# Relative attention: position scores over near keys with two key arrays, and queries masked by head parity before they are copied

### What does this kernel compute?

```python
# 32 sequences, t = 255, 8 heads of hd = 16, MAX_REL = 68
dist = jnp.clip(r[None, :] - r[:, None], -MAX_REL, MAX_REL)
rk2, rv2 = rel_k[dist + MAX_REL], rel_v[dist + MAX_REL]
attn1 = jnp.einsum('bhqd,bhkd->bhqk', rq, rk)
attn2 = jnp.einsum('bhqd,qkd->bhqk', rq, rk2)
attn = jax.nn.softmax((attn1 + attn2) * (1.0 / math.sqrt(c)), axis=-1)
w1 = jnp.einsum('bhqk,bhkd->bhqd', attn, rv)
w2 = jnp.einsum('bhqk,qkd->bhqd', attn, rv2)
```

### Which lines change?

The position scores of a block cover only the keys near enough to have a row of their own (near_keys). The far keys' term is part of the content scores instead: the keys are kept twice, once with the first and once with the last row of rel_k added to the bias, and each content matmul takes, for each half of the keys, the array of the side that fits (keys_for). The key table is kept twice as well, less its first or its last column, so that the near keys' position scores correct what the content has added; where a block's near keys lie on both sides of the cut, its position scores are split in two (near_parts). Apart from this the queries are masked by head parity over all partitions, high and low part, into q_hl, and then copied by pairs of heads into q_head; before, the copies were masked one by one.

```diff
+def near_keys(blk):
+    return max(0, BQ * blk - MAX_REL + 1), min(L, BQ * blk + BQ + MAX_REL - 1)
+
+def near_parts(blk):
+    lo, hi = near_keys(blk)
+    cut = (0, P, P, T)[blk // UB]
+    return [(end, a, b) for end, a, b in ((0, lo, min(cut, hi)), (1, max(cut, lo), hi)) if a < b]
...
+        def keys_for(k, u):
+            if u == 0:
+                return k[:, 1, :]
+            if u == NU - 1:
+                return k[:, 0, :]
+            return k[:].rearrange("p e (s c) -> p (e s) c", c=P)[:, 0:4:3, :]
...
-                                             k_p[r][kk][:],
+                                             keys_for(k_p[r][kk], u),
...
+                    if b == 0 and u == 0:
+                        pe.wait_ge(tables_made, 3)
                     for k in range(2):
-                        for f in range(2):
-                            n = 2 * f + k
-                            for c in range(4):
-                                off = KOFF - BQ * (UB * u + n) - QUAD * c
-                                last = nc.tensor.matmul(
-                                    s_ps[u % 2][32 * c:32 * c + 32, n, 0:L],
-                                    q_pos[r][64 * f:64 * f + 64, 8 * u + 4 * k + c].rearrange("p h i -> p (h i)"),
-                                    ktab[64 * f:64 * f + 64, off:off + L], start=False, stop=True,
-                                    skip_group_check=True)
+                        for part in range(len(near_parts(UB * u))):
+                            for f in range(2):
+                                n = 2 * f + k
+                                end, lo, hi = near_parts(UB * u + n)[part]
+                                for c in range(4):
+                                    off = KOFF - BQ * (UB * u + n) - QUAD * c
+                                    last = nc.tensor.matmul(
+                                        s_ps[u % 2][32 * c:32 * c + 32, n, lo:hi],
+                                        q_pos[r][64 * f:64 * f + 64, 8 * u + 4 * k + c].rearrange("p h i -> p (h i)"),
+                                        ktab_end[end][64 * f:64 * f + 64, off + lo:off + hi], start=False, stop=True,
+                                        skip_group_check=True)
...
-                    nc.scalar.activation(k_p[r][0][:], pa, ACT.Identity, bias=bk_sb[:]).then_inc(kh_ready, 1)
+                    for end in range(2):
+                        last = nc.scalar.activation(k_p[r][0][:, end], pa, ACT.Identity, bias=bk_end[:, end:end + 1])
+                    last.then_inc(kh_ready, 1)
...
-                    nc.scalar.activation(qT_h[:], pa, ACT.Identity, bias=bq_sb[:], scale=SCALE)
+                    for odd in range(2):
+                        nc.scalar.activation(q_hl[:, 0, odd], pa, ACT.Identity, bias=q_bias[:, odd:odd + 1],
+                                             scale=q_scale[:, odd:odd + 1])
                     nc.scalar.activation(qT[:], pa, ACT.Identity, bias=bq_sb[:], scale=SCALE).then_inc(q_ready, 1)
...
-                        for odd in range(2):
-                            last = nc.scalar.activation(of_head(q_head[r][0], k, odd), of_pair(qT, k), ACT.Copy,
-                                                        scale=mask2[32 * k:32 * k + 32, odd:odd + 1])
-                        last.then_inc(qh_ready, 1)
+                        nc.scalar.activation(of_heads(q_head[r][0], k), of_pair(0, k).bitcast(FP32), ACT.Copy)\
+                            .then_inc(qh_ready, 1)
...
-                    nc.vector.scalar_tensor_tensor(k_p[r][1][:], pa, bk_sb[:], k_p[r][0][:].bitcast(FP32),
-                                                   ALU.add, ALU.subtract).then_inc(kl_ready, 1)
+                    for end in range(2):
+                        last = nc.vector.scalar_tensor_tensor(k_p[r][1][:, end], pa, bk_end[:, end:end + 1],
+                                                              k_p[r][0][:, end].bitcast(FP32), ALU.add, ALU.subtract)
+                    last.then_inc(kl_ready, 1)
...
-                    nc.vector.tensor_tensor(qT_l[:], qT[:], qT_h[:].bitcast(FP32), ALU.subtract).then_inc(rest_ready, 1)
+                    for odd in range(2):
+                        last = nc.vector.scalar_tensor_tensor(q_hl[:, 1, odd], qT[:], mask2[:, odd:odd + 1],
+                                                              q_hl[:, 0, odd].bitcast(FP32), ALU.mult, ALU.subtract)
+                    last.then_inc(rest_ready, 1)
...
                     for k in pairs:
-                        part, n = slice(32 * k, 32 * k + 32), [32, T // QUAD, 2, QUAD]
-                        nc.vector.tensor_tensor(
-                            q_head[r][1][part, :, 2 * k:2 * k + 2, :], of_pair(qT_l, k).unsqueeze(2).to_broadcast(n),
-                            mask2[part].unsqueeze(1).unsqueeze(3).to_broadcast(n), ALU.mult).then_inc(ql_ready, 1)
+                        nc.vector.tensor_copy(of_heads(q_head[r][1], k), of_pair(1, k).bitcast(FP32)).then_inc(ql_ready, 1)
...
                     weights.wait(dve)
+                    nc.vector.tensor_scalar(q_scale[:], mask2[:], SCALE, None, ALU.mult).then_inc(set_up, 1)
+                    nc.vector.tensor_scalar(q_bias[:], mask2[:], bq_sb[:, 0:1], None, ALU.mult).then_inc(set_up, 1)
+                    nc.vector.tensor_scalar(bk_end[:], kends_sb[:], bk_sb[:, 0:1], None, ALU.add).then_inc(tables_made, 1)
+                    for end, at in ((0, 0), (1, KWIN - 1)):
+                        nc.vector.tensor_scalar(ktab_end[end][:], ktab[:], ktab[:, at:at + 1], None, ALU.subtract)\
+                            .then_inc(tables_made, 1)
```

More of the change, by code:

```diff
@@ L1452, in attention_weights @@
         "sw1": ([P, P], w["sw1"]), "sw3": ([P, P], w["sw3"]), "sw2": ([P, D], w["sw2"]),
+        "key_ends": ([P, 2], w["rel_kends"]),
         "key_table": ([P, KWIN], w["rel_ktab"]), "value_table": ([P, VWIN, HD], w["rel_vtab"])})
@@ L1466, in relative_attention @@
         x, xT, qT = m.sb("x", [P, 2, D]), m.sb("xT", [P, T]), m.sb("qT", [P, T])
-        k_p = [[m.sb(f"k{r}_{k}", [P, T], FP32R) for k in "hl"] for r in range(2)]
         v = [m.sb(f"v{r}", [P, 2, 2, H, VC]) for r in range(2)]
@@ L1471, in relative_attention @@
         eT = [m.sb(f"eT{s}", [P, 2, NBLK // 2, P]) for s in range(2)]
-        qT_h, qT_l = m.sb("qT_h", [P, T], FP32R), m.sb("qT_l", [P, T])
+        q_hl = m.sb("q_hl", [P, 2, 2, T], FP32R)
+        q_scale, q_bias, set_up = m.sb("q_scale", [P, 2]), m.sb("q_bias", [P, 2]), m.sem("set_up")
         q_rep = m.sb("q_rep", [P, H, T // 2])
@@ L1552, in relative_attention @@
         spread_n, var_n, root_n, newton_n = (m.sb(n, [P, REST]) for n in "spread_n var_n root_n newton_n".split())
+        k_p = [[m.sb(f"k{r}_{k}", [P, 2, T], FP32R) for k in "hl"] for r in range(2)]
+        ktab_end = [m.sb(f"ktab_end{k}", [P, KWIN]) for k in range(2)]
+        bk_end, kends_sb, tables_made = m.sb("bk_end", [P, 2]), weights.sb["key_ends"], m.sem("tables_made")
         y_in = [m.sem(f"y_in{c}") for c in range(NCH)]
@@ L1577, in run, with of_heads, of_pair @@
             tail()
[L1579 to L1583, removed]
+        def of_heads(q, k):
+            return q[32 * k:32 * k + 32, :, 2 * k:2 * k + 2, :]
+        def of_pair(part, k):
+            return q_hl[32 * k:32 * k + 32, part].rearrange("p o (g i) -> p g o i", i=QUAD)
+        def keys_for(k, u):
[4 more added lines that the diff above has]
+            return k[:].rearrange("p e (s c) -> p (e s) c", c=P)[:, 0:4:3, :]
         def ahead(b, u, n):
@@ L1968, in read_k @@
                         act.wait_ge(s_done, NU * (b - 1))
-                    nc.scalar.activation(k_p[r][0][:], pa, ACT.Identity, bias=bk_sb[:]).then_inc(kh_ready, 1)
+                    if b == 0:
+                        act.wait_ge(tables_made, 1)
+                    for end in range(2):
+                        last = nc.scalar.activation(k_p[r][0][:, end], pa, ACT.Identity, bias=bk_end[:, end:end + 1])
+                    last.then_inc(kh_ready, 1)
                 def read_q(b):
@@ L1975, in read_q @@
                         act.wait_ge(rest_ready, b)
-                    nc.scalar.activation(qT_h[:], pa, ACT.Identity, bias=bq_sb[:], scale=SCALE)
+                        act.wait_ge(qh_ready, 4 * b)
+                    else:
+                        act.wait_ge(set_up, 2)
+                    for odd in range(2):
+                        nc.scalar.activation(q_hl[:, 0, odd], pa, ACT.Identity, bias=q_bias[:, odd:odd + 1],
+                                             scale=q_scale[:, odd:odd + 1])
                     nc.scalar.activation(qT[:], pa, ACT.Identity, bias=bq_sb[:], scale=SCALE).then_inc(q_ready, 1)
@@ L2290, in keys_remainder @@
                         dve.wait_ge(s_done, NU * (b - 1))
-                    nc.vector.scalar_tensor_tensor(k_p[r][1][:], pa, bk_sb[:], k_p[r][0][:].bitcast(FP32),
-                                                   ALU.add, ALU.subtract).then_inc(kl_ready, 1)
```

(14 more changed lines are left out.)

### Where does the old version spend its time?

How to read it: one execution, slowest core, us unless ns; L and a number is a source line. 1 busy time by engine, 2 the same in 40 slices (tenths; PEclk the granted TensorE clock), 3 DMA queues, 4 the chain that set the end, 5 groups by cost and what they waited for, 6 DMA issues and landing times. The chain is left out here.

```text
span 1942.1 us, 59178 instructions
## 1 busy us (share of the span) xinstructions
PE 1714.1 (88%) x21927; PEld 1415.5 (73%) x21927; DVE 1400.2 (72%) x3278; ACT 943.5 (49%) x2369; POOL 907.3 (47%) x1742
## 2 busy tenths in 40 slices
PE   5999999999979983997899999999999999767740
PEld 4888888888857773997688888888888888544420
DVE  6777777777758874766877888788888887643324
ACT  2111111111128761775667777777777776323320
POOL 3333333333302665666132455455555555547771
PEclk9999999999989985999899999999999999878775
DMA  8900000000031002223333333333333433345537
GB/s 298 161 0 0 0 0 0 0 0 0 0 121 64 25 30 60 68 72 111 82 58 63 75 78 78 76 74 84 81 75 78 81 78 79 91 132 154 156 95 269
DMA packets 312955, 147.80 MB, mean 76 GB/s; under 512 B 205142, under 2 KB 291572, under 8 KB 312308
## 3 DMA queue, kind: packets, MB, share of 16 engines
q1 hardware_dynamic: 300164, 118.58, 26.2%
q0 software_dynamic: 12544, 25.91, 4.1%
HBM read 72.23 MB, written 73.37 MB: 75 GB/s over the span
## 5 line engine op out<-in xcount | busy, mean ns | idle before, releaser
L2188 POOL DMA_INDIRECT x_slots<-rel_x,rel_at x128 | 127.5, 996 | 210.6 <-PE rel_s_ps L1735 186.2
L2336 DVE TENSOR_REDUCE rel_neg_max<-rel_s_ps 128x4 f32<-128x1020 f32 x128 | 156.0, 1219 | 74.0 <-PE rel_s_ps L1735 73.0
L535 PE MATMUL tok_main_ps<-tok_w_h,tok_feat_h 128*128 128x512 f32 x512 | 204.9, 400 | 0.8 <-DVE tok_feat_low L99 0.8
L1995 ACT ACTIVATE rel_e<-rel_s_ps,rel_neg_max 128x255 f32<-128x255 f32 x512 | 200.5, 480 | 9.2 <-DVE rel_neg_max L2336 6.2
L535 PE MATMUL tok_main_ps<-tok_w_h,tok_feat_l 128*128 128x512 f32 x512 | 200.3, 391 | 0.0
L535 PE MATMUL tok_main_ps<-tok_w_l,tok_feat_h 128*128 128x512 f32 x512 | 200.1, 391 | 0.0
L84 POOL TENSOR_TENSOR tok_q_pre<-tok_v_q,tok_v 128x128 f32 (+1 forms) x32 | 39.0, 1219 | 309.7 <-DVE tok_q L274 295.1
L1719 PE MATMUL rel_s_ps<-rel_k_h,rel_q_head_h 128*128 128x256 f32 x512 | 155.5, 304 | 0.0
L1756 PEld LDWEIGHTS rel_t_ps<-all_k_ident,rel_e 128*128 128x128 f32 x1024 | 110.3, 141 | 55.0 <-issue 53.6
L294 DVE TENSOR_TENSOR tok_prod<-tok_main_ps,tok_v 128x1024 f32<-128x1024 f32 x64 | 78.4, 1224 | 97.0 <-PE tok_main_ps L540 97.0
L1719 PE MATMUL rel_s_ps<-rel_k_h,rel_q_head_l 128*128 128x256 f32 x512 | 145.3, 284 | 0.0
(11 more groups left out here) (411 smaller groups left out, 4783.7 us busy)
## 6 DMA issues: line engine op xcount, KB each, us to landing
rel_q_rep<-q_rows SPq DMA_DIRECT2D x256, 64.0 KB
o_rows<-rel_rv SPq DMA_DIRECT2D x256, 64.0 KB
x_slots<-early_zeros SPq DMA_DIRECT2D x16, 520.0 KB, 6.5
exp_x<-x_slots SPq DMA_DIRECT2D x32, 260.0 KB, 3.0
y_rows<-early_zeros SPq DMA_DIRECT2D x16, 512.0 KB, 6.5
final_y<-y_rows SPq DMA_DIRECT2D x16, 512.0 KB, 10.4
exp_x<-x_slots SPq DMA_DIRECT2D x72, 65.0 KB, 1.9
q_rows<-rel_qT SPq DMA_DIRECT2D x64, 64.0 KB, 1.9
```

The source lines that it names most:

```text
L535: nc.tensor.matmul(main_ps[s][:, cols], feat[fk][:, s, j, :], w_p[wk][:, j, cols], start=(j == 0 and (fk, wk) == (0, 0)), stop=False)
L1995: last = nc.scalar.activation(e[u % 2][:, n, 0:L], s_ps[u % 2][:, n, 0:L], ACT.Exp, bias=neg_max[u % 2][:, n:n + 1])
L2188: nc.gpsimd.indirect_dma_start(x1_slots[:], bass.IndirectOffsetOnAxis(ap=at[n][:, k, t:t + 1], axis=0), x1[n][:, t, k, :], None).then_inc( ...
L2336: nc.vector.tensor_reduce(neg_max[u % 2][:], s_ps[u % 2][:, :, 0:L], AX.X, ALU.max, negate=True)\
```

### What were the times without the change?

| | before |
|---|---|
| median of 3 runs | 1942.84 us (1941.9 to 1945.61) |
| profiled execution, own time | 1943.96 us |
| its span | 1942.1 us |
| TensorE busy | 1714.1 us (88%) |
| VectorE busy | 1400.2 us (72%) |
| ScalarE busy | 943.5 us (49%) |
| GpSimd busy | 907.3 us (47%) |

### What was expected?

TensorE was taken to bound the relative-attention stage. 46 us saved on position scores, against 6 us of new wait for the key remainder, gave minus 40 us: 1903 us, range 1884 to 1924.

### Faster or slower?

New time over old: 1.0135, so slower.

The changed kernel takes 1967.35 us (1965.96 to 1970.64) where the kernel before takes 1941.49 us: the ratio is 1.0135, 95% interval 1.0121 to 1.0148. It is 26 us slower, and the prediction had it 40 us faster. The whole loss lies in the relative-attention stage: the first position scores start at 939.3 us before and 939.8 us after, the last turn_e at 1666.0 and 1689.8 us, and the two profiled executions differ by 22 us.

What follows compares the result with a forecast made beforehand.

Steps and rivals of the forecast that it cites:

- The columns taken away save 46 us of TensorE time: Position scores in the relative-attention stage: fewer columns save 1.26 to 1.66 us per sequence, 40 to 53 us, say 46.
- Twice the instructions cost nothing beyond their pace: Split position scores of slots 1 and 2: at 14.4 ns per instruction 0.92 us a slot, by columns 0.72 us.
- TensorE sets the pace, so what it loses shortens the stage: Relative-attention stage: TensorE busy all the window, VectorE 83%, ScalarE 75%; its savings shorten the stage until another engine's wait.
- ScalarE's added reads are off its path: ScalarE in the relative-attention stage: four masked copies for eight, plus two reads, off the path; no time put down.
- The query projection waits longer for the doubled key remainder, 6 us: VectorE's key remainder (475 ns), done twice before the query projection: 0.2 us of new wait per sequence, 6 us.
- The way to a slower time: a price for each instruction instead of each column: Position matmuls: slots 0 and 3 save nothing, 1 and 2 double, plus 65 us, near 2008 us; chance of slower 0.06.

### Why was the prediction wrong?

The main cause of the loss is the split. It adds 128 instructions to each sequence's stream on TensorE, 4,096 in all, in the part where they already run closest together. The trace shows instruction loads of 16,384 bytes, 256 instructions each, and more often than before TensorE now reaches the end of such a block while the next is still being loaded. Cutting the same matmuls in two in the kernel before, at the same columns and results, made it 27 us slower (1967.8 against 1940.9 us), with late block starts (the time by which first instructions of blocks come late) of 24 us where they made 4 us. Undoing the split in the changed kernel, at the price of leaving out one side's far-key correction, made it 36 us faster (1931.6 us), of which 15 us are scores that are shorter in themselves; late block starts fell from 26 to 7 us. The second cause is the order of ScalarE's three reads of the query product, where there were two: the key and query changes alone, with the position scores of before (the far keys' term is then wrong), cost 16 us, and putting the plain read and read_rv, ScalarE's read of the value positions, ahead of the two masked reads left 3 to 4 us of it (ratio 1.0020).

Step by step:

- *The columns taken away save 46 us of TensorE time.* The mechanism was right, the size was not. A slot that is not split fell from 1.02 to 0.63 us where 0.49 us was forecast, a split slot to 0.91 us where 0.92 us was forecast by the pace of instructions and 0.72 us by columns. That is 1.0 us for each sequence, 32 us in all. Why the slots that are not split take 0.63 us and not 0.49 us stays open.
- *Twice the instructions cost nothing beyond their pace.* This is the step that failed with the most weight: the extra instructions were priced at 14.4 ns each, the pace of the value-position matmuls, and nothing was put down for loading them. The pace was right (14.2 ns measured); how soon a whole block is through was not looked at. Value positions, values and position scores stand in a row: before, 208 weight loads and matmuls took 2.59 us there, after, 272 take 2.48 us. Nearly all blocks that come late start 2.2 to 3.0 us after their load began, and that load began 2.7 us, in the median, after the block before had started. Late block starts: 4 us before, 26 us after. Why these loads begin later than the others (0.9 us in the median of all) stays open.
- *TensorE sets the pace, so what it loses shortens the stage.* It was busy all of the time, and yet hardly behind it lay a second limit: the lap from the query projection over ScalarE's read, SyncE's transfers of queries and rows, VectorE's sum of these rows with the output (combine) and turn_o, TensorE's transposes of the output, back to the query projection. It had about 1 us at most to spare in a sequence of 22.8 us (an estimate: rows were picked up 3.4 us after their load was issued, and 2.4 to 3.2 us, in the medians, where VectorE waited for them). The forecast allowed for another engine's wait, but put down only the key remainder's. A wait that is not seen at full TensorE load appears as soon as the load falls: turn_o waited 2.0 us for VectorE before and 13.9 us after. Of that, 6.4 us fall on six times at which VectorE had itself waited for the rows; most of the rest are times at which it was busy without a pause and came about 0.4 us late. Even with the split undone (one side's far-key correction left out) and ScalarE's order mended, 46 us less position scores between 985 us and the end of the stage gave 23 us (1921.1 against 1943.9 us).
- *ScalarE's added reads are off its path.* Wrong. The engine was idle for a quarter of the time, but turn_e of slot 3 waits for read_rv, which stands behind them: 11 us in 27 sequences of the changed kernel, 0.7 us before, and 5 us with near keys and the two reads of before, so part of it comes with the shorter scores. SyncE's queue waits for the last of the three. The order alone shows it: with the key and query changes and the scores of before, the same instructions with the masked reads last took 1947.4 us for 1956.5 us. With read_rv first but the plain query read later, the kernel with near keys in one matmul per piece went from 1931.6 to 1972.8 us, so when the query read is done matters more than how many reads there are.
- *The query projection waits longer for the doubled key remainder, 6 us.* Right in kind, and near in size: the profile counts 5.3 us of waiting after and 1.1 us before, and counted from the instruction ahead of it to its second matmul the projection takes 10 us more in the stage.
- *The way to a slower time: a price for each instruction instead of each column.* This was the forecast's one way to a slower time, near 2008 us. The time did end on that side, but not in that way: the slots that are not split did get shorter with their columns.

Counted from the start of each TensorE instruction to the start of the next, the loss can be placed. From a slot's first position score to the turn_e behind it took 136.1 us in all before and 132.9 us after: of the 32 us that the shorter scores save, 3 us are left, for late block starts and ScalarE's read hold TensorE up there. turn_o comes 14.8 us later after the instruction ahead of it, and the query projection costs its 10 us more. That is 22 of the 23 us by which the stage grew, from 726.7 to 750.1 us. The waits hide each other in part: with ScalarE's order mended, the changed kernel came down by 9 us only, to 1958.0 us.

### What carries over to other kernels?

Before an instruction on a busy engine is cut in two, count the instructions that will run back to back there, and compare the time of 256 of them with the time that the trace shows from the start of an instruction load to the block's first instruction, and with how late after the block before that load begins. Gaps labelled "issue" that lie a multiple of 256 instructions apart point to these loads; others with that label can be a semaphore that the profile does not show, as turn_e's were. An engine that is busy all of the time is not proof that the stage is as long as its work: follow the longest cross-engine loop of an iteration as well, transfers included, and take what is spare in it as the most that can be gained. When an operation becomes several, put the one that others wait for first.

### What did the runs show of the hardware that was not expected?

TensorE's instructions come in packets of 16,384 bytes, 256 instructions each, and a packet takes 0.9 to 1.8 us in the stage (1.05 us in the median before, 1.15 us after); when TensorE waits for it, its first instruction mostly runs 1.2 to 1.7 us after the packet has landed. The Trainium skill, "Runtime: NRT & Kernel Launch", section "Instruction fetch mechanics", describes refills in 16 KiB blocks of 256 instructions, and the trace agrees (16 packets for 4,096 instructions). That section of the Trainium skill holds the loads to be mostly hidden behind the pace at which instructions are issued; here the measurement differs, with 26 us of late block starts in the changed kernel, and the measurement decides.

The clock fell as well. In the kernel after, the granted clock is 0.98 in three of the seven 100 us windows from 950 to 1650 us; before, it is 0.98 in one of them and 1.00 in the other six. The two falls to the lower level (1.2 GHz) that are new come right behind late block starts, 1.9 us late at 1090.10 us and 2.0 us late at 1444.3 us: the granted clock is 0.50 from 1092 to 1094 and from 1447 to 1449 us. That the gaps made it fall is not shown; no fall came behind a start 1.7 us late at 1139.0 us.

The copies by pairs of heads cost 434 ns on VectorE where the masked products took 694 ns, for the same 32x512 elements.
